# A new order and layout of the attention stage, with the sums mix + x on VectorE

**Profile.** How to read it: one execution, slowest core, us unless ns; L and a number is a source line. 1 busy time by engine, 2 the same in 40 slices (tenths; PEclk the granted TensorE clock), 3 DMA queues, 4 the chain that set the end, 5 groups by cost and what they waited for, 6 DMA issues and landing times. The chain is left out here.

```text
span 1577.8 us, 39556 instructions
## 1 busy us (share of the span) xinstructions
PE 1269.9 (80%) x17110; PEld 936.9 (59%) x17110; DVE 1070.7 (68%) x2336; ACT 699.3 (44%) x1170; POOL 552.9 (35%) x447
## 2 busy tenths in 40 slices
PE   3889989889899889889999887221499999999900
PEld 1456666556566556556665666121499999999800
DVE  4567677777776676676677675576576767677568
ACT  1344344344344344344344343142355665675426
POOL 4123133123232123123133131300566676676232
PEclk7898898898898798797797897555699999999955
DMA  4101111111121111111111201430355655665385
GB/s 114 43 22 48 44 53 46 44 55 43 45 60 38 44 55 43 44 51 47 45 50 35 58 30 30 153 147 32 100 142 147 168 163 130 167 175 139 59 245 198
DMA packets 96030, 132.30 MB, mean 84 GB/s; under 512 B 12784, under 2 KB 75504, under 8 KB 95344
## 3 DMA queue, kind: packets, MB, share of 16 engines
q1 hardware_dynamic: 72432, 91.22, 19.3%
q0 software_dynamic: 14912, 30.16, 8.2%
q10 hardware_dynamic: 8512, 8.39, 1.5%
HBM read 77.56 MB, written 35.39 MB: 72 GB/s over the span
## 5 line engine op out<-in xcount | busy, mean ns | idle before, releaser
L397 POOL TENSOR_TENSOR mix<-mix,xT 128x1024 f32<-128x1024 f32 x80 | 171.2, 2140 | 362.3 <-DVE mix L596 362.3
L772 PEld LDWEIGHTS LV<-R,K 64*32 64x32 f32 x9728 | 137.9, 125 | 79.3 <-issue 55.8
L772 PE MATMUL LV<-R,K 64*32 64x32 f32 x9728 | 150.0, 215 | 22.7 <-DVE Wl L636 12.6
L405 POOL TENSOR_TENSOR yrs<-yvar,neghalf 128x8 f32<-128x8 f32 x32 | 52.6, 1657 | 279.0 <-DVE yvar L680 279.0
L1570 PE MATMUL YB<-w2h,hh 128*128 128x256 f32 x512 | 145.4, 284 | 0.0
L1570 PE MATMUL YB<-w2l,hh 128*128 128x256 f32 x512 | 144.1, 281 | 0.0
L1570 PE MATMUL YB<-w2h,hl 128*128 128x256 f32 x512 | 144.1, 281 | 0.0
L1352 POOL DMA_INDIRECT tmp_acc<-yg,tokadd x64 | 123.1, 1924 | 45.7 <-DVE yg L1477 31.0
L596 DVE SCALAR_TENSOR_TENSOR mix<-FB,cols,xx 128x512 f32<-128x512 f32 x160 | 112.1, 742 | 34.5 <-PE FB L809 34.3
L809 PE MATMUL FB<-loras,w2s 128*128 128x512 f32 x160 | 79.2, 583 | 68.8 <-DMA loras<-lora_l 68.8
L1459 DVE TENSOR_TENSOR hl<-hid,hh 128x512 fp32r<-128x512 f32 x128 | 86.2, 693 | 51.0 <-ACT hh L1407 51.0
(11 more groups left out here) (246 smaller groups left out, 2968.4 us busy)
## 6 DMA issues: line engine op xcount, KB each, us to landing
fw<-in_fc1T SPq DMA_DIRECT2D x16, 1024.0 KB, 7.7
fw<-in_fc2T SPq DMA_DIRECT2D x16, 1024.0 KB, 10.6
tmp_table<-table SPq DMA_DIRECT2D x16, 544.0 KB, 3.0
tmp_acc<-zeros POOLq DMA_DIRECT2D x4, 2080.0 KB, 17.5
xT<-in_xT SPq DMA_DIRECT2D x16, 512.0 KB, 3.7
xtok<-in_x SPq DMA_DIRECT2D x16, 512.0 KB, 3.9
loras<-lora_h SPq DMA_DIRECT2D x128, 64.0 KB, 2.0
loras<-lora_l SPq DMA_DIRECT2D x128, 64.0 KB, 2.0
```

The source lines that it names most:

```text
L397: me.did(g.tensor_tensor(mix[f][:, :, :], mix[f][:, :, :], xT[:, :, 1:T + 1], ALU.add), "front", f"x{f}")
L772: ins = mm(LV[s0:s0 + w, par, o:o + w], k[i, hp, t0 + s0:t0 + s0 + w], r[i, hp, t0 + tt:t0 + tt + w], start=True, stop=True, tile_position ...
```

**Timings so far.**

| | before |
|---|---|
| time, median of 3 runs | 1587.12 us (1586.62 to 1593.54) |
| time of the profiled execution | 1579.58 us |
| its span in the profile | 1577.8 us |
| TensorE (PE) busy | 1269.9 us, 80% |
| VectorE (DVE) busy | 1070.7 us, 68% |
| ScalarE (ACT) busy | 699.3 us, 44% |
| GpSimd (POOL) busy | 552.9 us, 35% |

**Reference program.**

```python
xx = shift(x) - x                          # the token before, less this one
lora = tanh((x + xx * maa_x) @ maa_w1).reshape(B, T, 5, 32)
m = einsum('btfd,fdc->fbtc', lora, maa_w2) # mw, mk, mv, mr, mg
xw, xk, xv, xr, xg = (x + xx * (maa_f + mf) for f in w, k, v, r, g)
r, k, v = xr @ Wr, xk @ Wk, xv @ Wv        # (256 x 256)
g = tanh(xg @ gate_w1) @ gate_w2           # 256 -> 64 -> 256
w = time_decay + tanh(xw @ decay_w1) @ decay_w2
y = wkv6(r, k, v, exp(-exp(w)), u)         # 4 heads of 64: S = w * S + k v, y = r (S + u k v)
x = layernorm(x + (groupnorm(y) * g) @ Wo)
xn = x / rms(x) * norm_weight              # then router, experts, weighted sum, layernorm
```

**Patch.** The attention stage is written anew. (1) The low-rank part is a part of its own (`L`), issued for round n + 2 while the front of n + 1 runs (`AHEAD`), and the orders in `TURNS` are new and finer. (2) dec1 and gate1 are made in one bank, each in one half of the array's columns; the second products of decay and gate go in turn to the two halves of its rows; the gate's results are kept for two rounds. (3) State products and y are made per head: S has 64 instead of 128 columns, y of even and odd heads stand in two banks. (4) The matmuls of a level alternate between the two halves of the rows. (5) The sums mix + x are made by VectorE, not GpSimd. (6) `norm_weight` no longer multiplies the table's rows: it is folded into the router's weights, and applied in the expert stage where rows are split; the scaling by 1/rms is on ScalarE, not VectorE. (7) PSUM banks are handed out in the order of use (`Banks`).

```diff
-    "pe": "BFBF BTBT FBTF BTFB FFBF BTFF TBTB TBFF BF",
-    "act": "TFTT BBBF BFTB FTTF TFFF",
-    "dve": "BTFB TFBT BTFB TFBT FTFB TFTF P",
-    "pool": "TTFF TFTF F",
+AHEAD = {"L": 2, "P": 2, "F": 1, "B": 0, "T": -1, "K": 2, "I": 2, "X": 0, "S": -1}
+    "pe": "FBFBFFBFFBTFTBFTFBTFFBFFBFBBTBTBTLTLF",
+    "act": "TFFFTBTBBFFBFFBTTTTTFTFFLTLF",
+    "dve": "FBFFFBBFFBTTBTBTBFTFBBTBTBTFFBTBFPPFTLTFL",
+    "pool": "TTTT",
+    "sp": "ISXK",
...
@@ TensorE, a level @@
-                for par in range(2):
-                    i = slice(N * par, N * par + N)
-                    for c in range(CH):
...
-                            for s0, w, tt, o in parts:
+                for c in range(CH):
...
+                        for s0, w, tt, o in parts:
+                            for par in range(2):
+                                i = slice(N * par, N * par + N)
...
@@ TensorE, decay and gate @@
-                me.need("pool", "front", "xw", n)
-                chan_major("dec1", W1["w"], mix["w"], m=64)
...
-                for hp, job in ((0, "dec0"), (1, "dec2")):
-                    out = bank(job)
-                    me.did(mm(out[:, :], W2["w"][:, hp * P:hp * P + P], dec1[:, :], start=True, stop=True),
-                           "front", job)
...
-                chan_major("gate1", W1["g"], mix["g"], m=64)
...
-                        me.did(mm(bank(f"g{hp}")[:, :], W2["g"][:, hp * P:hp * P + P], gate1[:, :], start=True,
-                                  stop=True), "back", f"g{hp}")
+                me.need("dve", "front", "xw", n)
+                me.need("dve", "front", "xg", n)
+                out = FB.take(me, "dg", n)
+                for a in range(HP):
+                    for f, lo in (("w", 0), ("g", 64)):
+                        ins = mm(out[lo:lo + 64, :], W1[:, a, lo:lo + 64], mix[f][:, a, :], start=(a == 0),
+                                 stop=(a == HP - 1), tile_position=(0, lo))
+                me.did(ins, "front", "dg")
...
+                def second(hp, dec):
+                    for job, lo in ((dec, 0), (f"g{hp}", 64)):
+                        out = FB.take(me, job, n)
+                        me.did(mm(out[:, :], W2[lo:lo + 64, hp * P:hp * P + P], dg[lo:lo + 64, :], start=True, stop=True,
+                                  tile_position=(lo, 0)), "front", job)
...
@@ TensorE, state and y @@
-                            ins = mm(out[:, o:o + P], KT[:, c, hp * P:hp * P + P],
-                                     vn_[:, c, hp * P:hp * P + P], start=True, stop=True)
+                        for par in range(2):
+                            rows, i = slice(N * par, N * par + N), slice(hp * P + N * par, hp * P + N * par + N)
+                            o = c * P + hp * N
+                            ins = mm(out[rows, o:o + N], KT[:, c, i], vn_[:, c, i], start=True, stop=True,
+                                     tile_position=(0, N * par))
...
-                            mm(out[:, o:o + P], R[:, hp, c * P:c * P + P], S[:, c - 1, hp, :],
-                               start=True, stop=False, skip_group_check=True)
+                            for par in range(2):
+                                rows = slice(N * par, N * par + N)
+                                mm(outs[par][:, o:o + N], R[rows, hp, c * P:c * P + P], S[rows, c - 1, hp, :],
+                                   start=True, stop=False, skip_group_check=True, tile_position=(N * par, 0))
...
@@ GpSimd @@
-                    me.did(g.tensor_tensor(mix[f][:, :, :], mix[f][:, :, :], xT[:, :, 1:T + 1], ALU.add),
-                           "front", f"x{f}")
...
@@ VectorE @@
-                used = {"w": ("r1", n - 1), "k": ("gate1", n - 1), "v": ("v1", n - 1), "r": ("dec1", n), "g": ("k1", n)}
-                for f in MIXES:
+                used = {"g": ("r1", n - 1), "w": ("v1", n - 1), "k": ("k1", n - 1), "r": ("dg", n), "v": ("dg", n)}
+                for f in MIX_ORDER:
                     me.need("pe", "front", *used[f])
...
+                    me.need("dve", "front", f"m_{f}1", n)
+                    me.did(v.tensor_tensor(mix[f][:, :, :], mix[f][:, :, :], xT[:, :, 1:T + 1], ALU.add), "front",
+                           f"x{f}")
...
-                for c in range(CH):
-                    me.need("act", "tail", f"x2_{c}", n)
-                    me.did(v.scalar_tensor_tensor(table[:, c, 0:C], x2all[:, n * CH + c, :], rn[:, c:c + 1], nwb[:, :],
-                                                  ALU.mult, ALU.mult), "tail", f"xn{c}")
...
@@ ScalarE @@
+                for c in range(CH):
+                    me.need("act", "tail", f"x2_{c}", n)
+                    me.did(a.activation(table[:, c, 0:C], x2all[:, n * CH + c, :], ACT.Identity, bias=zero[:, :],
+                                        scale=rn[:, c:c + 1]), "tail", f"xn{c}")
```

More of the change, by code:

```diff
@@ L47 @@
 RMS_EPS = 1e-5
[L52 to L58, removed]
@@ L69 @@
-ACT_BACK = ["g0", "g1"] + [f"at{q}" for q in range(4)] + ["at32a", "at32b", "at64", "kt0", "kt1"]
+PE_FRONT = (["m_g0", "m_g1", "m_w0", "m_w1", "m_k0", "m_k1", "dg", "k0", "k1", "m_r0", "m_r1", "dec0", "g0", "r0", "r1",
+             "dec2", "g1", "m_v0", "m_v1", "l1", "v0", "v1"])
+ACT_LORA = ["lora_a", "lora_ah", "lora_b", "lora_bh"]
+ACT_FRONT = ["dg", "k0", "k1", "dec0e", "g0", "dec0", "r0", "r0u", "r1", "r1u", "dec2e", "g1", "dec2", "k2", "r2",
+             "v0", "v1"]
+MIX_ORDER = ("g", "w", "k", "r", "v")
@@ L70 @@
+PE_BACK = [f"l{b}" for b in LEVELS[1:]] + ["kt0", "kt1", "u", "y"]
+BB_READER = {"kt0": ("act", "back", "kt0"), "kt1": ("act", "back", "kt1"), "u": ("dve", "back", "s2"),
+             "y0": ("dve", "tail", "t0"), "y1": ("dve", "tail", "t1")}
+ACT_BACK = [f"at{q}" for q in range(4)] + ["at32a", "at32b", "at64", "kt0", "kt1"]
 DVE_BACK = ([s for b in LEVELS[1:5] for s in (f"a{b}", f"r{2*b}", f"k{2*b}", f"w{2*b}")]
-            + [s for b in LEVELS[5:] for s in (f"r{2*b}", f"k{2*b}", f"w{2*b}")]
@@ new lines, with rounds @@
+    "act": "TFFFTBTBBFFBFFBTTTTTFTFFLTLF",
+    "dve": "FBFFFBBFFBTTBTBTBFTFBBTBTBTFFBTBFPPFTLTFL",
+    "pool": "TTTT",
+    "sp": "ISXK",
+}
+def rounds(pattern, **parts):
+    for r in range(-2, NB + 1):
+        pieces = {turn: parts[turn](r + AHEAD[turn]) for turn in parts if 0 <= r + AHEAD[turn] < NB}
+        for turn in pattern:
+            if turn in pieces:
+                next(pieces[turn])
+        for turn, part in pieces.items():
+            assert next(part, "end") == "end", f"{turn} has pieces left"
@@ L126, with __init__, take @@
+class Banks:
+    def __init__(self, banks, reader):
+        self.banks, self.reader = banks, reader
+        self.uses, self.of = [], {}
+    def take(self, me, job, n):
+        if len(self.uses) >= len(self.banks):
+            old, m = self.uses[-len(self.banks)]
+            me.need(*self.reader[old], m)
+        self.of[job, n] = self.banks[len(self.uses) % len(self.banks)]
+        self.uses.append((job, n))
+        return self.of[job, n]
 class Counts:
@@ L175, in stage_a @@
         Wp = {n: sb(f"W{n}", [P, HP, C]) for n in "rkvo"}
-        W1 = {n: sb(f"W1{n}", [P, HP, 64]) for n in "wg"}
-        W2 = {n: sb(f"W2{n}", [64, C]) for n in "wg"}
+        W1 = sb("W1wg", [P, HP, P])
+        W2 = sb("W2wg", [P, C])
         rwT = sb("rwT", [P, HP, 32])
@@ L195, in stage_a @@
         mixbuf = [sb(f"mix{i}", [P, HP, T]) for i in range(3)]
-        mix = {f: mixbuf[i % 3] for i, f in enumerate(MIXES)}
+        mix = {f: mixbuf[i % 3] for i, f in enumerate(MIX_ORDER)}
         lora = sb("lora", [P, T])
@@ L203, in stage_a @@
         loras = sb("loras", [P, 5, T], F32R)
-        dec1 = sb("dec1", [64, T])
+        dg = sb("dg", [P, T])
         dece = sb("dece", [P, T])
-        gate1 = sb("gate1", [64, T])
         RU = sb("r_next", [P, 2, HP, T])
@@ L266, in stage_a @@
         table_out, logits_out = sem("table_out"), sem("logits_out")
[L267 to L271, removed]
+        order = {("pe", "lora"): ["lora_a", "lora_b"], ("act", "lora"): ACT_LORA,
+                 ("dve", "lora"): ["lora_al", "lora_bl"], ("dve", "pre"): ["xx", "xxx0", "xxx1"],
+                 ("pe", "front"): PE_FRONT, ("act", "front"): ACT_FRONT, ("dve", "front"): DVE_FRONT,
+                 ("pe", "back"): PE_BACK, ("act", "back"): ACT_BACK,
+                 ("dve", "back"): DVE_BACK, ("pe", "tail"): PE_TAIL, ("act", "tail"): ACT_TAIL,
+                 ("dve", "tail"): DVE_TAIL, ("pool", "tail"): POOL_TAIL}
         done = {key: sem("_".join(key)) for key in order}
@@ L276, in Steps @@
             return EngineSteps(eng, name, counts)
[L279 to L286, removed]
@@ L310, in _, with stack, xT_ahead @@
                 sp.dma_start(Wp[n][:, :, :], io[f"W{n}"].rearrange("(a p) n -> p a n", p=P)).then_inc(consts_in, 16)
-            for n, name in (("w", "decay"), ("g", "gate")):
-                sp.dma_start(W1[n][:, :, :], io[f"{name}_w1"].rearrange("(a p) n -> p a n", p=P)).then_inc(consts_in, 16)
```

(141 more changed lines are left out.)

548 lines of the change are left out of this document (249 added, 299 removed).

**Estimate beforehand.** TensorE was taken to bound the attention stage: about 10 of 60 us a round saved over 16 rounds, 160 us at most, less a quarter, so 120 us, for 1465 us; 8 times in 10 within 1410 to 1535.

**Effect.** The edit saved 3.0% of the run time.

| | before | after |
|---|---|---|
| time, median | 1589.42 us (4 runs, 1586.62 to 1593.54) | 1540.44 us (4 runs, 1535.51 to 1550.00) |
| ratio | | 0.9697 (95% interval 0.9644 to 0.9751) |
| first to last exp of the router, 15 rounds | 845.6 us, 56.4 a round | 798.3 us, 53.2 a round |

Faster by 49 us, not by the 122 us that were forecast, and outside the range. The profiled execution of after took 1550.0 us, the slowest of its four: the part behind the attention stage was 8 to 13 us longer than in the other profiles here. So the attention stage is compared by its rounds.

What follows compares the result with a forecast made beforehand.

Steps and rivals of the forecast that it cites:

- The low-rank part starts half a round earlier: On TensorE in the attention stage: mixing products no longer wait for the copies of loras, 3.7 us a round.
- Decay and gate in two halves of the array: On TensorE: products into and out of 64 channels become pairs; if each overlaps, about 2 and 4 us a round go.
- a pair of 2.0 and 4.2: On TensorE: the products of decay and gate out of 64 channels, in us a round; overlapping was to save about 4.
- State products per head: On TensorE in the attention stage: making the state products per head saves perhaps 1 us a round more.
- The sums cost VectorE 6.8 us a round: On VectorE: five sums, each twice the size of a 128x512 K product, add about 6.8 us a round.
- the collisions: On VectorE: K products took 2.49 us under a GpSimd sum, 0.68 alone; ending this gives back a guessed 4 us.
- VectorE would begin to matter: In the attention stage: VectorE stays near 43 us a round, which begins to matter when a round is 50.
- the granted clock, 0.87: TensorE's clock over 600 us of the attention stage, ten rounds, in which it was busy for 550 us.

**Why the prediction was wrong.**

The direction was right, for 49 us where 122 were forecast. The main cause of what is missing is one wait of TensorE: the change was to remove it, and it grew. With nothing changed but the place of the copies it waits for, the new kernel took 1507.2 us, 81 us faster than the kernel before. The steps, one by one:

- **The low-rank part starts half a round earlier, so the mixing products no longer wait for its copies into loras (3.7 us a round).** This is the step that failed. The part is issued for the round after next, but in TensorE's order it stands at the end of the round, 5.8 us before the first product that needs it, and the copies stood in SyncE's order behind six stores and loads that become ready at the same time. The wait grew, from 47.2 to 71.5 us in 15 rounds. With nothing but the copies put first on SyncE the wait was 3.6 us and the kernel took 1507.2 us, 33 less; with no copies at all after the first sequence 1486.4. Even a removed wait was not worth its length: with the copies first TensorE waits for VectorE at the same place, which is 97% busy there.
- **Decay and gate in two halves of the array save 6 us a round.** The mechanism was right, the size was not. With decay and gate undone into one product after the other the kernel took 1570.6 us, 30 more, and TensorE's busy time rose by 2.6 us a round. The price came from a row that was measured at half clock: the gate's products took 1098 ns each in the kernel before, and 715 ns with the same code once TensorE was kept busy ahead of them. The sum was off as well: it took 4 us off a pair of 2.0 and 4.2, of which half is 3.1, and the 4.2 is 3.8, since the 44 records of that row are eleven rounds of 56.4 us and not ten of 60.
- **State products per head save perhaps 1 us a round.** They save 0.7 (23.8 us in 15 rounds before, 13.9 after). The products for y, made per head too, took that back: 101.3 us before, 110.3 after, for a reason that was not tried alone.
- **The sums cost VectorE 6.8 us a round and give back the collisions (a guess of 4).** Right. The sums take 6.1 us a round. K products went from 1155 to 684 ns, and the products over K and R together take 3.6 us a round less. VectorE was busy for less than before (548.9 us for 590.7). With the sums on GpSimd again the kernel took 1552.7 us, 12 more, at the edge of what the runs resolve. The forecast that VectorE would begin to matter was right too.
- **What the prediction left out: the clock.** It read the granted clock, 0.87, as given. It was the mean of two levels, with a cause: each round TensorE went idle in the wait for loras and then worked at 1.2 GHz, in the kernel before for 14 to 18 us. Keeping it busy in that wait with products of constants, and nothing else, made the kernel before 52 us faster (1532.3 us), as much as the whole change.

**What the 49 us are.** Over 15 rounds TensorE's busy time fell by 100.6 us and its idle time rose by 53.3. Two causes make up most of the fall. The halves of decay and gate are one: without them TensorE is busy for 39 us more. The clock, which comes back sooner, is the other: TensorE did 206 us of its work at 1.2 GHz before and 107 after. That this is worth about 40 us is an estimate, no run of the new kernel shows it: in the kernel before, products of constants in the wait brought the work at 1.2 GHz from 206 to 71 us, and its busy time, without these products, fell by 54.

One thing that brings the clock back sooner, and in the kernel before almost enough by itself, is the order of the levels' small matmuls, which now alternate between the two halves of the array's rows: that edit alone made the kernel before 45 us faster (1543.8 us, with 127 us of work at 1.2 GHz), by the clock and by shorter levels together (131.6 us of TensorE in 15 rounds before, 108.1 with it). The parts do not add up: undone in the new kernel one at a time, the alternation is worth 17 us, the halves 30, the sums 12, and the longer wait takes back 33 that the copies' place alone returns. The Trainium skill (TensorE: Matmul & The Clock Gate, The mechanism) says that a weight load overlaps running matmuls only when their row groups differ. The traces fit this, though the overlap itself is not shown, since a matmul's end is modelled: the 448 records of the last level, all at clock 1.00, took 26.1 us of TensorE before and 16.1 with the alternation, their weight loads 24.6 and 14.6.

Not settled is what else shortens the stretch at 1.2 GHz, since with the alternation undone the new kernel still did only 126 us of its work at that clock: which of the other work behind the wait (transposes and the gate's products stood there before) kept the clock low was not tried alone. Nor were the new orders as a whole, the products per head, the place of `norm_weight` and the handing out of the banks.

**What to carry to other kernels.**

Ask of a granted clock below 1 where in the round it falls and what TensorE did before it: a short wait for a DMA may cost more behind it than in it, and rows measured there are priced at half clock. A part that is issued ahead wins only if the whole chain behind it moves, so look where it stands in each engine's order, the DMA queue's too. When a wait of the bottleneck engine is to go, read which engine is busy through it: here the wait fell by 68 us, the time by 33, and VectorE was 97% busy at its place.

**What was not expected of the hardware.**

- Four products thrown away, 3.7 us a round, made the kernel before 52 us faster: the clock stayed at its upper level in most rounds (mean 0.95 for 0.86). In the new kernel five of them brought the clock to 0.95 too, from 0.90, and changed nothing in the time (1539.2 us for 1540.4).
- The same matmuls in another order (row halves alternating) brought the clock back sooner in the kernel before and shortened the levels' TensorE time from 131.6 to 108.1 us.
- A product of VectorE over 128x32 elements took 1859 ns on the mean under sums on GpSimd, and 189 without them.
- Column halves and row halves overlap by less than a factor of two as the trace shows it: the four products of decay and gate took 63.8 us with halves and 114.5 without, over the same rounds.
